# A decoder layer of three mixers: half the output product mixed into the next group's gather, transposes and VectorE's order moved

## The chip, the cores and the metric

The kernel runs on one core of one Trainium2 chip. The time is what one execution takes on the device, in microseconds (us). The kernel before took 445.69 us, the median of three runs (445.33 to 446.03).

## What is computed

A token mixer with a gated scan, a WKV mixer over a given context and a layer of single-row experts follow each other, each with a residual and a layer norm. 8 sequences of 128 tokens, 256 channels. Cut to what matters here:

```python
x = layernorm(x + scan(sigmoid(x Wg + b), tanh(x Wv + b)))
x = layernorm(x + wkv(time_decay, time_first, k=x, v=ctx))
h = silu(x W_up + b_up) W_down + b_down             # 128 values per token
sx, sy = top8(h W_q . keys)                         # two halves, 8 heads, 45 keys each
sc, idx = top8(sx + sy); i = ix * 45 + iy           # 64 of 2048 experts per token
z = silu((h . down_embed[i]) * softmax(sc))
x = layernorm(x + sum_i z_i up_embed[i])
```

## The kernel before

The 1024 tokens are four **groups** of 256, two sequences each, tokens along the free axis. Instructions of each engine stand in the order in which the code below writes them, in one queue per engine that never reorders, and semaphores join the queues. A **round** works on three groups at once: the output end of one group (`experts`), the middle of the next (`mixers`) and the front of the one after (`ahead`). There are three rounds; ahead of them a part fills the pipeline for groups 0 and 1, and behind them a **tail** does the output end of group 3. The third round has no `ahead`.

No row of an embedding table is fetched. For each token, `z` (L102) multiplies `h` with all 2048 rows of the down table, and ScalarE stores the result as three bf16 parts, each part's rest made by a product with a negative identity (`z_rest` L115). The chosen expert's number is split into 128 rows by 16 columns. The row numbers go to a scratch in DRAM (`rows` L312), come back broadcast to all partitions in four quarters of 32 tokens, and VectorE's `row` (L861) makes one-hot matrices of them in place.

In a round, TensorE does in this order (`one_round` L1204):

- **gather** (L1139): for each token and sequence three products of 64 x 16 with the one-hot rows, 768 passes in four quarters, with `mean` and `var` of the second layer norm of `mixers` between them. VectorE masks each quarter's bank with the column one-hot and sums it (L866, L876), and `weigh1`, `weigh2` and `wcols` (L881 to L903) make the weighted columns.
- **up**, **down**, **sim** (L1062 to L1100) of `mixers`; `best` (L772) on VectorE takes the top eight of each head.
- **attn** (L1030) of `ahead`, then eight **spread** banks (L1155) that put each token's weights on a 128 x 16 grid, each turned by a transpose (`turn` L1173) after ScalarE has copied it.
- the **choice stage**: ten `z_step`s of `mixers`, three copies by ScalarE each, and between them the **output product** of `experts` (`outp` L1183): 32 products of f32, 128 x 256, 16 for each of the two sequences. Meanwhile VectorE runs `choose1` to `choose4`, `wkv1` and `wkv2` of `ahead`, and `row` as the broadcasts land. `wkv3` (L763) needs a numerator that GpSimd makes (L399).

The spread needs the one-hot rows turned as well: `turn_rows` (L325) issues four DMA transposes on SyncE's queue, quarters 0 and 1 as soon as their own row is made, 2 and 3 when the gather is over. SyncE also stores the group's output (L335), which ScalarE's first spread copy of the next group waits for (L560), since both use the tile `AT`. GpSimd's queue loads the inputs of coming groups (L389).

## Time and profile before

| what | value |
|---|---|
| runs, median (lowest to highest) | 445.69 us (445.33 to 446.03) |
| profiled execution, its own time | 447.92 us |
| its span, first to last instruction | 446.1 us |
| TensorE busy, share of the span | 356.4 us, 80% |
| VectorE, ScalarE, GpSimd busy | 291.3, 174.7, 37.7 us |
| granted TensorE clock, mean | 0.795 of 2.4 GHz |
| DMA packets, bytes moved | 75783, 43.61 MB |

The profiled execution is 2.2 us above the median of the runs. The granted clock stands at one of two levels, 1.0 or 0.5, in each stretch; the mean over a stretch is what a row shows. "Issue" is time in which an engine waited for nothing that the profile can name. A busy share is an average over stages: which engine sets the end of a stage is read from that stage's rows.

### The profile page before, as it was taken

The page shows a single profiled execution, that of the slowest core. Times are in us where ns is not written, and L with a number is a line of the kernel's source. Part 1 is how long each engine was busy: PE and PEld are TensorE (multiplying, and loading weights), DVE is VectorE, ACT ScalarE, POOL GpSimd, SP SyncE. Part 2 cuts the span into 40 slices and gives each one's busy share as a digit, 9 for nine tenths or more (in the row PEclk, how much of TensorE's full clock was granted, in tenths as well). Part 3 has the DMA queues.
Part 4 walks back from the last instruction along what each step waited for, and adds up shares of the span by engine and source line. Part 5 has one row for each costly group of instructions (what it writes and reads, how often), then busy time and mean ns, then how long its engine had stood idle before and what let it go on. Part 6 is the DMA issues. An engine that isn't in the chain of part 4 may idle for free.

```text
span 446.1 us, 12810 instructions
## 1 busy us (share of the span) xinstructions
PE 356.4 (80%) x5592; PEld 305.7 (69%) x5592; DVE 291.3 (65%) x949; ACT 174.7 (39%) x327; POOL 37.7 (8%) x38
## 2 busy tenths in 40 slices
PE   5440794294899988996899979998999699978885
PEld 4230482263788767995797767987986589878785
DVE  2279546997574489899580799899726972746101
ACT  2351154292012286771203466940134566401520
POOL 7005104001000000060000000130000000000000
PEclk9675589596556998997559989995579899955999
DMA  8900100008918200099219000594090007914600
GB/s 261 343 1 0 47 1 1 1 0 330 243 25 130 62 3 1 17 388 196 46 28 164 2 3 2 199 287 109 4 190 2 3 3 291 254 51 89 107 1 24
DMA packets 75783, 43.61 MB, mean 98 GB/s; under 512 B 68944, under 2 KB 72528, under 8 KB 73424
## 3 DMA queue, kind: packets, MB, share of 16 engines
q1 hardware_dynamic: 74672, 41.21, 37.1%
q0 software_dynamic: 480, 1.57, 1.6%
q8 instruction: 44, 0.72, 0.7%
q10 hardware_dynamic: 576, 0.01, 0.1%
q14 instruction: 11, 0.09, 0.1%
HBM read 24.83 MB, written 1.18 MB: 58 GB/s over the span
## 4 chain that ended last, share of the span: by engine, by line
PE 69%; DVE 15%; issue 6%; DMA 4%; ACT 4%; SPq 1%; DVEq 0%; ACTq 0%
PE bank L1028 50%; PE bank L1199 13%; DVE sidx L784 3%; PE bank L1118 2%; PE bank L1180 2%; DMA oh_row<-oh_row 2%; DVE sval L779 2%; SPq L332 1%; DMA oh_row<-a_scratch 1%; DVE bb L760 1%; DMA wa<-attn_WT 1%; PE bank L1195 1%; DVE wcol L899 1%; DVE rstd L702 1%; DVE y L716 1%
## 5 line engine op out<-in xcount | busy, mean ns | idle before, releaser
L1028 PE MATMUL bank<-Z,oh_row 128*64 128x16 bf16 x3072 | 81.9, 204 | 20.7 <-issue 13.9
L1028 PEld LDWEIGHTS bank<-Z,oh_row 128*64 128x64 bf16 x3072 | 79.6, 149 | 26.8 <-issue 26.6
L1199 PE MATMUL bank<-ue,A 128*128 128x256 f32 x256 | 61.5, 388 | 0.0
L1199 PEld LDWEIGHTS bank<-ue,A 128*128 128x128 f32 x256 | 59.0, 307 | 2.5
L533 ACT CAST Z<-bank 128x512 bf16<-128x512 f32 x96 | 50.3, 598 | 21.8 <-PE bank L1028 16.7
L1028 PE MATMUL bank<-hT,deT 128*128 128x256 f32 x128 | 36.4, 411 | 13.6 <-DVE sidx L784 13.6
L1028 PEld LDWEIGHTS bank<-hT,deT 128*128 128x128 f32 x128 | 31.5, 306 | 16.2 <-issue 15.5
L1028 PE MATMUL bank<-aa,wup 128*128 128x256 f32 x128 | 38.1, 468 | 0.5 <-DVE aa L704 0.5
L1028 PEld LDWEIGHTS bank<-aa,wup 128*128 128x128 f32 x128 | 30.5, 242 | 7.1 <-issue 1.2
L899 DVE TENSOR_TENSOR wcol<-oh_col,w 64x1536 bf16<-64x1536 bf16 x32 | 30.4, 951 | 7.3 <-PE bank L1028 6.9
L864 DVE TENSOR_SCALAR oh_row<-oh_row,row_id 128x4096 bf16<-128x4096 bf16 x16 | 23.9, 1516 | 16.5 <-DMA oh_row<-a_scratch 16.4
L1028 PE MATMUL bank<-y,mean_w 128*128 128x256 f32 x32 | 14.6, 605 | 22.7 <-DVE y L770 14.8
L563 ACT COPY AT<-bank 128x512 f32<-128x512 f32 x32 | 18.6, 588 | 21.3 <-PE bank L1028 21.3
L1028 PEld LDWEIGHTS bank<-y,mean_w 128*128 128x128 f32 x32 | 8.4, 290 | 25.9 <-issue 19.3
L1028 PE MATMUL bank<-xT,wa 128*128 128x256 f32 x64 | 19.2, 467 | 8.6 <-DMA wa<-attn_WT 5.5
L406 POOL TENSOR_TENSOR scr<-scr,vT 128x512 f32<-128x512 f32 x4 | 7.5, 1876 | 205.4 <-ACT scr L489 205.4
L1180 PE MATMUL bank<-ident,AT 128*128 128x128 f32 x128 | 22.8, 306 | 1.4 <-ACT A L567 0.8
L1028 PEld LDWEIGHTS bank<-xT,wa 128*128 128x128 f32 x64 | 15.2, 242 | 12.5 <-DMA wa<-attn_WT 5.5
L1028 PE MATMUL bank<-oh_row,wcol 128*32 128x128 bf16 x768 | 18.8, 258 | 6.0 <-issue 5.5
L784 DVE FIND_INDEX8 sidx<-sval,bank 128x8 uint32<-128x45 f32 x128 | 23.1, 204 | 0.0
L1028 PEld LDWEIGHTS bank<-oh_row,wcol 128*32 128x32 bf16 x768 | 16.2, 155 | 9.8 <-issue 8.0
L554 ACT ACTIVATE wr<-zs 128x64 f32<-128x64 f32 x8 | 2.0, 255 | 53.1 <-DVE zs L884 53.1
(152 smaller groups left out, 530.4 us busy)
## 6 DMA issues: line engine op xcount, KB each, us to landing
oh_row<-a_scratch SPq DMA_DIRECT2D x16, 1024.0 KB, 7.7
ue<-up_embed SPq DMA_DIRECT2D x1, 2048.0 KB, 11.8
wup<-W_upT SPq DMA_DIRECT2D x1, 1024.0 KB, 7.5
deT<-down_embed_T SPq DMA_DIRECT2D x1, 1024.0 KB, 7.2
out<-AT SPq DMA_DIRECT2D x4, 256.0 KB, 3.4
xT<-xT_in POOLq DMA_DIRECT2D x3, 256.0 KB, 7.8
vT<-ctxT_in POOLq DMA_DIRECT2D x3, 256.0 KB, 8.1
wa<-attn_WT SPq DMA_DIRECT2D x1, 512.0 KB, 4.2
```

Source lines behind the costliest of these rows:

```text
L332: sp.dma_start_transpose(oh_rowT[n], oh_row[:, n * QP:(n + 1) * QP, :].rearrange("p t s -> p (t s)")).then_inc(s_ohrT[n], 16)
L406: nc.gpsimd.tensor_tensor(num, ea[:, W:2 * W], vT[:, :, :].rearrange("p k t -> p (k t)"), ALU.mult)
L533: nc.scalar.copy(Z3[:, part, 2 * n:2 * n + 2, :].rearrange("p b t -> p (b t)"), ps_ring[n % 4][:, :]).then_inc(s_zpart[part], 1)
L563: nc.scalar.copy(AT[:, n % 2, :], ps_pair[n % 2][:, :]).then_inc(s_at, 1)
L779: last = nc.vector.max(sval[:, r, hf, h, :], ps[:, h * NK:(h + 1) * NK])
L784: last = nc.vector.max_index(sidx[:, r, hf, h, :], sval[:, r, hf, h, :], ps[:, h * NK:(h + 1) * NK])
L864: nc.vector.tensor_scalar(o, o, row_id[:, 0:1], None, ALU.is_equal).then_inc(s_ohr, 1)
L899: last = nc.vector.tensor_tensor(wcol[rows, n % 2, :, r * NB:(r + 1) * NB, :], oh_col[rows, :, c].unsqueeze(1).broadcast_to([SLOTS, 3, NB, ...
L1028: return nc.tensor.matmul(out_, lhsT, rhs, start=start, stop=stop)
L1118: nc.tensor.matmul(ps_ring[n % 4][:, :], neg_ident[:, :], Z3[:, part, 2 * n:2 * n + 2, :].rearrange("p b t -> p (b t)"), start=False, stop ...
L1180: last = nc.tensor.transpose(ps_turn[:, q * P:(q + 1) * P], AT[:, n % 2, q * P:(q + 1) * P], ident[:, :])
L1199: last = nc.tensor.matmul(ps_out[r][:, 0:D], A[:, r, b, :], ue[:, b, :], start=False, stop=b == NB - 1, skip_group_check=True)
```

## The change

- **Output product.** `outp` in the choice stage does the first sequence's 16 products alone. The second sequence's 16 (`outp_rest`) stand one by one between the pieces of the next group's gather, which is cut into four pieces of 48 passes per quarter; in the tail, two products stand behind each of the first eight pieces. The two layer-norm passes inside the gather move into its third and fourth quarter. The gather's banks change so that the output bank of the second sequence stays free.
- **Output norm.** `out_stats` and `out_norm` move from the end of a round into the next gather, on VectorE and ScalarE, and the store moves with them. On SyncE's queue it stands behind the transposes of quarters 2 and 3.
- **Transposes.** Quarters 0 and 1 wait for all four rows.
- **GpSimd.** In the rounds its numerator goes to VectorE (three more operations in `wkv3`), and the loads of inputs go to SyncE's queue.
- **VectorE.** The column products of the fourth quarter come ahead of the scan; the layer norm of `ahead` comes behind `choose4`; `wkv2` stands between the second and third `row`, `wkv3` behind the fourth. Ahead of the rounds `wkv2(1)` moves from before `best(0, 0)` to behind `choose4(0)`.
- **Spread.** The first two banks come ahead of `attn`, and the layer-norm passes of `ahead` leave the spread for the choice stage.

```diff
@@ SyncE
             def turn_rows(g, n):
                 if n < 2:
-                    sp.wait_ge(s_ohr, g * NQ + n + 1)
+                    sp.wait_ge(s_ohr, g * NQ + NQ)
...
                 turn_rows(experts, 2)
                 turn_rows(experts, 3)
+                if not first_group(experts):
+                    store(experts - 1)
+                if ahead is not None and ahead + 1 < GROUPS:
+                    next_x(ahead + 1)
                 rows(mixers)
                 turn_rows(mixers, 0)
                 turn_rows(mixers, 1)
-                store(experts)
+                if ahead is not None and ahead + 1 < GROUPS:
+                    next_ctx(ahead + 1)
...
             turn_rows(GROUPS - 1, 2)
             turn_rows(GROUPS - 1, 3)
+            store(GROUPS - 2)
             store(GROUPS - 1)
@@ VectorE
+                if isinstance(g, int) and g < 2:
+                    dve.wait_ge(s_num, g * 2 + 2)
+                else:
+                    nc.vector.tensor_tensor(uk, ea[:, 0:W], aa[:, 0:W], ALU.mult)
+                    num_step(g, nc.vector.tensor_tensor(num, ea[:, W:2 * W], flat2(vT), ALU.mult))
+                    num_step(g, nc.vector.tensor_tensor(num, num, uk, ALU.add))
@@ TensorE
+            def outp_rest(g, b):
+                if g >= 0:
+                    last = nc.tensor.matmul(ps_out[1][:, 0:D], A[:, 1, b, :], ue[:, b, :], start=False, stop=b == NB - 1,
+                                            skip_group_check=True)
...
-                gather(experts, 0)
+                for n in range(2):
+                    for piece in range(PIECES):
+                        gather(experts, n, piece)
+                        outp_rest(experts - 1, n * PIECES + piece)
+                gather(experts, 2, 0)
+                outp_rest(experts - 1, 8)
                 mean(mixers, 1)
...
                 sim(mixers, 1)
+                spread(experts, 0)
+                spread(experts, 1)
                 if ahead is not None:
                     attn(ahead)
-                spread(experts, 0)
```

TensorE at the seam of two groups, in the program before: the last passes of the choice stage (L1118 is `z_rest`, L1199 the output product) and the gather (64x16).

```order
L1118 MATMUL bank<-Z,neg_ident 128x512 x2
L1199 MATMUL bank<-ue,A 128x256 x4
L1118 MATMUL bank<-Z,neg_ident 128x512
L1199 MATMUL bank<-ue,A 128x256 x4
L1028 MATMUL bank<-Z,oh_row 64x16 x192
L1028 MATMUL bank<-y,mean_w 128x256 x2
L1028 MATMUL bank<-Z,oh_row 64x16 x192
L1028 MATMUL bank<-sq,mean_w 128x256 x2
L1028 MATMUL bank<-Z,oh_row 64x16 x384
```

The same seam in the changed program (L1166 is `outp_rest`), as far as the first pieces:

```order
L1140 MATMUL bank<-Z,neg_ident 128x512 x3
L1232 MATMUL bank<-ue,A 128x256 x4
L1158 MATMUL bank<-ident,bp 128x128 x2
L1050 MATMUL bank<-Z,oh_row 64x16 x48
L1166 MATMUL bank<-ue,A 128x256
L1050 MATMUL bank<-Z,oh_row 64x16 x48
L1166 MATMUL bank<-ue,A 128x256
```

One product of 256 columns now stands behind every 48 passes of 16 columns; the `mean` stands behind the ninth such piece instead of the fourth.

VectorE in the changed program, behind the `wkv1` of `ahead`: the `row`s (L874), `wkv2` (L761 to L765) and `wkv3` (L770 to L780), whose numerator is L776 to L778.

```order
L874 TENSOR_SCALAR oh_row<-oh_row,row_id 128x4096 x2
L761 TENSOR_TENSOR scr<-scr,vT 128x512
L764 SCALAR_TENSOR_TENSOR aa<-scr 128x512
L765 SCALAR_TENSOR_TENSOR bb<-scr 128x512
L874 TENSOR_SCALAR oh_row<-oh_row,row_id 128x4096 x2
L770 TENSOR_TENSOR scr<-scr,bb 128x512
L771 TENSOR_TENSOR scr<-scr 128x512
L772 RECIPROCAL scr<-scr 128x512
L776 TENSOR_TENSOR scr<-scr,aa 128x512
L777 TENSOR_TENSOR scr<-scr,vT 128x512
L778 TENSOR_TENSOR scr<-scr 128x512
L779 TENSOR_TENSOR scr<-scr 128x512
```

Before, `wkv2` stood ahead of the first two rows and `wkv3` between the second and third; the three numerator operations were GpSimd's.

SyncE's queue at the tail, before (L332 is a transpose, L337 a store; the semaphore `out_normed` says that a group's output is ready):

```order
L332 DMA_TRANSPOSE oh_rowT<-oh_row 128x32x128 [waits onehot_row_ready] x2
L337 DMA out<-AT 128x2x256 [waits out_normed]
L332 DMA_TRANSPOSE oh_row<-oh_row 128x32x128 [waits onehots_turned_quarter0,gathered_ready]
L332 DMA_TRANSPOSE oh_row<-oh_row 128x32x128 [waits onehots_turned_quarter1,gathered_ready]
L337 DMA out<-AT 128x2x256 [waits out_normed]
```

And in the changed program:

```order
L344 DMA_TRANSPOSE oh_rowT<-oh_row 128x32x128 [waits onehot_row_ready] x2
L344 DMA_TRANSPOSE oh_row<-oh_row 128x32x128 [waits onehots_turned_quarter0,gathered_ready]
L344 DMA_TRANSPOSE oh_row<-oh_row 128x32x128 [waits onehots_turned_quarter1,gathered_ready]
L349 DMA out<-AT 128x2x256 [waits out_normed] x2
```

The store of group 2 has moved behind the two transposes that wait for the last gather.

## Rows read from the trace of the kernel before

**Rows 1.** The page's chain that ended last, by engine.

```profile
PE 69%; DVE 15%; issue 6%; DMA 4%; ACT 4%; SPq 1%; DVEq 0%; ACTq 0%
```

**Rows 2.** Windows: stretch, us; busy PE, PEld, DVE, ACT, POOL; PEclk, DMA share, GB/s.

```profile
201.38:231.55 30.17, 23.99 (x777) 22.05 (x776) 22.54 (x36) 3.37 (x8) 1.04 (x1) 0.57 0.55 85
231.55:241.00 9.45, 9.45 (x37) 7.94 (x34) 3.38 (x8) 2.78 (x7) 0.00 (x0) 0.75 1.03 162
...
247.60:269.97 22.37, 18.53 (x437) 15.22 (x436) 20.60 (x140) 14.74 (x27) 0.00 (x0) 0.92 0.01 3
269.97:297.05 27.08, 26.91 (x128) 24.43 (x128) 24.74 (x49) 19.77 (x36) 6.04 (x3) 1.00 0.49 174
297.05:322.97 25.92, 24.06 (x778) 22.06 (x777) 22.75 (x36) 3.36 (x8) 0.00 (x0) 0.58 0.43 77
300.50:301.15 0.65, 0.00 (x1) 0.00 (x0) 0.62 (x2) 0.00 (x0) 0.00 (x0) 1.00 2.03 40
301.15:302.33 1.18, 0.00 (x0) 0.00 (x0) 1.18 (x2) 0.00 (x0) 0.00 (x0) 0.50 0.73 160
383.57:406.98 23.41, 19.66 (x769) 19.05 (x768) 14.47 (x29) 2.05 (x4) 0.00 (x0) 0.64 0.47 92
```

**Rows 3.** Timeline of PE, gather of the second round; start, us, work, idle before.

```profile
201.38 3.39 PE L1028 MATMUL bank<-Z,oh_row 128*64 128x16 bf16 x165
209.12 0.87 PE L1028 MATMUL bank<-Z,oh_row 128*64 128x16 bf16 x27 [4.34 <-issue]
209.92 2.07 PE L1028 MATMUL bank<-y,mean_w 128*128 128x256 f32 x4
...
221.21 10.41 PE L1028 MATMUL bank<-Z,oh_row 128*64 128x16 bf16 x384
```

**Rows 4.** Page's instruction-fetch queue (packets, MB), timeline of SP's queue.

```profile
q8 instruction: 44, 0.72, 0.7%
...
197.51 12.52 SPq L332 DMA_TRANSPOSE oh_rowT<-oh_row  x2
```

**Rows 5.** Timeline of PE, spread stage of the second round.

```profile
258.42 1.03 PE L1028 MATMUL bank<-oh_row,wcol 128*32 128x128 bf16 x48
259.38 0.66 PE L1180 MATMUL bank<-ident,AT 128*128 128x128 f32 x4
261.86 1.13 PE L1028 MATMUL bank<-y,mean_w 128*128 128x256 f32 x4 [1.82 <-DVE y L718]
```

**Rows 6.** Timeline of PE, then of DVE, in the part ahead of the rounds.

```profile
70.11 2.66 PE L1028 MATMUL bank<-score_w,hT 128*128 128x360 f32 x8 [0.72 <-ACT hT L509]
...
72.37 0.69 DVE L756 TENSOR_TENSOR scr<-scr,vT 128x512 f32<-128x512 f32 x1 [2.68 <-ACT scr L487]
...
76.50 0.21 DVE L779 MAX8 sval<-bank 128x8 f32<-128x45 f32 x1
```

**Rows 7.** Timeline of DVE, end of first round; group of the rows (busy, mean ns | idle).

```profile
195.36 4.33 DVE L864 TENSOR_SCALAR oh_row<-oh_row,row_id 128x4096 bf16<-128x4096 bf16 x2
...
201.06 3.35 DVE L767 RECIPROCAL scr<-scr 128x512 f32<-128x512 f32 x1
...
L864 DVE TENSOR_SCALAR oh_row<-oh_row,row_id 128x4096 bf16<-128x4096 bf16 x16 | 23.9, 1516 | 16.5 <-DMA oh_row<-a_scratch 16.4
```

**Rows 8.** Timeline of PE, last group: a stall in its gather, first turn, output.

```profile
388.64 3.11 PE L1028 MATMUL bank<-Z,oh_row 128*64 128x16 bf16 x128 [1.05 <-issue]
...
410.76 1.11 PE L1180 MATMUL bank<-ident,AT 128*128 128x128 f32 x4
...
425.73 1.16 PE L1195 MATMUL bank<-ident,x2keep 128*128 128x128 f32 x8 [0.67 <-ACT A L567]
426.72 14.54 PE L1199 MATMUL bank<-ue,A 128*128 128x256 f32 x64
```

**Rows 9.** Timeline of SP's queue in the tail; page's row of the store.

```profile
406.97 10.40 SPq L332 DMA_TRANSPOSE oh_row<-oh_row  x2
...
out<-AT SPq DMA_DIRECT2D x4, 256.0 KB, 3.4
```

More of the change, by code:

```diff
@@ L410, in wkv3 @@
                 nc.gpsimd.tensor_tensor(num, num, uk, ALU.add).then_inc(s_num, 1)
-            def one_round(experts, mixers, ahead):
-                if ahead is not None:
-                    wkv3(ahead)
-                if ahead is not None and ahead + 1 < GROUPS:
-                    next_x(ahead + 1)
-                    next_ctx(ahead + 1)
-            next_x(1)
             wkv3(0)
-            next_ctx(1)
-            next_x(2)
             wkv3(1)
-            next_ctx(2)
-            for g in range(GROUPS - 1):
-                one_round(g, g + 1, g + 2 if g + 2 < GROUPS else None)
         @block.scalar
@@ L946, in one_round @@
                 best(mixers, 1)
+                wcols(experts, 3)
                 if ahead is not None:
                     scan(ahead)
-                wcols(experts, 3)
-                if ahead is not None:
-                    mean(ahead, 0)
                 choose1(mixers)
@@ L954, in one_round @@
                 if ahead is not None:
-                    var(ahead, 0)
+                    mean(ahead, 0)
                 choose3(mixers)
@@ L958, in one_round @@
                 if ahead is not None:
+                    var(ahead, 0)
                     wkv1(ahead)
-                    wkv2(ahead)
                 row(mixers, 0)
@@ L963, in one_round @@
                 if ahead is not None:
-                    wkv3(ahead)
+                    wkv2(ahead)
                 row(mixers, 2)
                 row(mixers, 3)
+                if ahead is not None:
+                    wkv3(ahead)
                 col(mixers)
-                out_stats(experts, 0)
-                out_stats(experts, 1)
-                out_norm(experts, 0)
-                out_norm(experts, 1)
                 restart()
@@ L989, in _ @@
             wkv1(1)
-            wkv2(1)
             best(0, 0)
@@ L996, in _ @@
             choose4(0)
+            wkv2(1)
+            row(0, 0)
+            row(0, 1)
             wkv3(1)
-            for n in range(NQ):
-                row(0, n)
+            row(0, 2)
+            row(0, 3)
             col(0)
@@ L1008, in _ @@
             weigh1(GROUPS - 1, 0)
+            out_stats(GROUPS - 2, 0)
+            out_stats(GROUPS - 2, 1)
+            out_norms(GROUPS - 2)
+            out_restart()
             weigh2(GROUPS - 1, 0)
+            gather(GROUPS - 1, 2)
+            gather_sum(GROUPS - 1, 2)
             wcols(GROUPS - 1, 0)
             wcols(GROUPS - 1, 1)
-            for n in range(2, NQ):
-                gather(GROUPS - 1, n)
-                gather_sum(GROUPS - 1, n)
+            gather(GROUPS - 1, 3)
+            gather_sum(GROUPS - 1, 3)
             weigh1(GROUPS - 1, 1)
@@ L1066, in up @@
                     pe.wait_ge(s_zpart[2], g * NBANK + BASE)
-                if j >= 2 and not first_group(g):
-                    pe.wait_ge(s_gused, (g - 1) * NQ + j - 1)
+                if j != 2 and not first_group(g):
+                    pe.wait_ge(s_gused, (g - 1) * NQ + (1, 2, 0, 4)[j])
                 pe.wait_ge(s_ln, g * 2 + 2)
@@ L1143, in gather @@
                     pe.wait_ge(s_ast, g * NBANK + BASE)
-                if n == 3:
-                    pe.wait_ge(s_ob, g * PAR + BASE)
                 pe.wait_ge(s_ohr, g * NQ + n + 1)
-                for i in range(QP):
+                for i in range(piece * QP // PIECES, (piece + 1) * QP // PIECES):
                     t = n * QP + i
@@ L1270, in _ @@
             for n in range(NQ):
-                gather(GROUPS - 1, n)
+                for piece in range(PIECES):
+                    gather(GROUPS - 1, n, piece)
+                    if n < 2:
+                        outp_rest(GROUPS - 2, 2 * (n * PIECES + piece))
+                        outp_rest(GROUPS - 2, 2 * (n * PIECES + piece) + 1)
             spread(GROUPS - 1, 0)
```

187 lines of the change are left out of this document (112 added, 75 removed).

## The prediction, before the changed kernel ran

> **What bounds the kernel now.** I read the chain of waits first: TensorE holds 69% of the span, VectorE 15%, "issue" 6% [rows 1]. So the end is TensorE's queue with its gaps, and the windows say stage by stage what lies in it [rows 2]. The reader should see three things there. The choice stage, from 269.97, is full: TensorE works 26.91 of 27.08 us at clock 1.00. The stage from the end of `sim` to it (`attn` and the spread) takes 22.37 with 18.53 busy, so 3.84 are waits. The gathers are the slow places: 30.17 us in round 2 and 25.92 in round 3, at mean clocks 0.57 and 0.58, and 23.41 in the tail. The timeline tells why. A gather pass costs 3.39 / 165 = 20.5 ns before the clock falls, and 10.41 / 384 = 27.1 ns after [rows 3]. The fall follows an idle of TensorE: 4.34 us in round 2 [rows 3]; in round 3 TensorE is idle from 300.50 to 302.33, at clock 1.00 for 0.65 us and at 0.50 for the other 1.18 [rows 2]. Once down, it stays down to the gather's end. The 4.34 is put down to "issue", while SyncE's two transposes run from 197.51 to 210.03 [rows 4] and TensorE resumes at 209.12. I read it as a late instruction fetch: the fetch queue moves 44 packets of 16 KB over the same DMA engines [rows 4].
>
> **The sum, part by part,** against this execution (447.92 us).
>
> *Ahead of the rounds.* `sim` starts at 70.11 and lasts 2.66, so its first half is there at about 71.5. The first top-eight runs at 76.50, since `wkv2` stands ahead of it, itself late for ScalarE (2.68 of idle at 72.37) [rows 6]. Without it `best` starts 5.0 earlier, and the first round with it. The moved work (76.50 - 72.37 = 4.1) lands where VectorE waits for the row numbers' way through DRAM, 16.4 us of idle over four groups, 4.1 each [rows 7]: hidden. If that cover fails, the 4.1 come back. **-5.0** (0.9 to 5.0).
>
> *From the end of sim to the next gather*, round 2: 22.37 + 27.08 = 49.45 [rows 2]. An output product costs 14.54 / 32 = 0.454 [rows 8], and 16 leave: -7.3. The waits of 3.84 go at most: one is the 1.82 for VectorE's `y` [rows 5], whose layer norm moves to the choice stage. That leaves 38.3. ScalarE has 14.74 + 19.77 = 34.5 of its own in this stretch and becomes nearly the bound. The first turn now stands behind two spreads (0.96 each by their starts [rows 5]) and `attn`, with ScalarE's gates ahead of its copy, so some waits come back: 0 to 3.8 (all of them), taken as 1.8, halfway. Makes 40.1: **-9.3** for round 2, and as much for round 1, which has the same stages. Round 3 has no `ahead`, so I count the products alone: **-7.3**.
>
> *The mixed gather of rounds 2 and 3* (round 1 has no group before it, so its gather stays). One piece at the full clock is 48 x 0.0205 + 0.454 = 1.44. Nine take 12.9; then `mean` wants `y`. VectorE's path from the gather's start: second row, `wkv2`, two more rows, `wkv3`, `y`. Rows cost 1.52 in the mean [rows 7], three are 4.6; `wkv2`'s three operations at 0.69 [rows 6] are 2.1; `wkv3` has the reciprocal, 3.35 [rows 7], and six at 0.69 with GpSimd's three (4.1); `y` 0.7. That is 14.8, a wait of 1.9. With rows at 4.33 / 2 = 2.17 [rows 7] it is 3.8; with the row numbers late, more; I take 2.0. Round 3's idle of 0.65 + 1.18 = 1.83 ended with the clock down [rows 2], so I take it down behind this wait. A half-clock product costs between 0.454 x 2.07 / 1.13 = 0.83 (by `mean` at either clock [rows 3, 5]) and 0.91 (double); I take 0.89. Seven pieces at 48 x 0.0271 + 0.89 = 2.19 make 15.3, the two layer-norm passes 4.1. Sum 12.9 + 2.0 + 15.3 + 4.1 = 34.3: **+4.1** against 30.17, **+8.4** against 25.92. `up` runs as today.
>
> *The tail's gather.* Eight pieces with two products: 8 x (0.98 + 0.91) = 15.1; 384 passes at 27.1 ns, 10.4; and a stall as today's of 1.05 [rows 8]. 26.5 against 23.41: **+3.1** (with a stall of 4.34, +6.4; with the clock up throughout, 2.5 less).
>
> *The tail's spread.* ScalarE's first spread copy waits for the store of group 2, since both use `AT`; so does all behind it on ScalarE, and TensorE's turn for that copy. The store now stands on SyncE behind the two transposes that start at the gather's end T = 406.97 and hold the queue 10.40, and lands 3.4 after issue [rows 9]: T+13.8. The first turn, today at 410.76 = T+3.8 [rows 8], comes at T+14.4 with a copy of 0.6. Behind it stand eight turns at some 0.6 and six spreads at 0.96: 10.4 at the full clock, 12.4 with a part at half, and 1.7 of copies and gaps to the output's first pass: T+28.5, against 425.73 = T+18.7 [rows 8]. **+9.8**; at the full clock +7.8, with today's stretch behind the turn unshortened +10.6. In the rounds SyncE has the same order, but turns there come behind `up`, `down`, `sim` and `attn`, 9.45 and more [rows 2] behind the gather's end, where the store lands at T+13.8: nothing.
>
> *Rest.* The transposes of quarters 0 and 1 start later and end later; the spreads that read them come some 17 us behind the gather, while a transpose takes 12.52 / 2 [rows 4]: 0. What fetch stall goes or comes with them is in the first rival. GpSimd's work leaves; its cost beside VectorE was the difference between rows at 2.17 and 1.52, in the sum above already. SyncE's loads of inputs fill a queue that waits anyway: 0.
>
> Sum: -5.0 - 9.3 - 9.3 - 7.3 + 4.1 + 8.4 + 3.1 + 9.8 = -5.5. This execution is 2.2 above the median; against 445.69 it gives **440** us.
>
> By the Trainium skill ("TensorE: Matmul & The Clock Gate", "HAM oscillation — how this bites in real kernels"), the clock falls where compute bursts are shorter than the waits for data between them. The wait of 2 behind nine pieces of work is not such a pattern, and by that rule the clock would hold, the second rival, 421. The trace speaks against it: in round 3 the clock fell in 1.83 us of idle behind 3.45 of passes and 27 of full work [rows 2].
>
> **The rivals.**
> 1. *A fetch stall in the first pieces (slower).* The choice stage's end is dense in broadcasts, and a stall in the gather's first passes is in today's rows twice: 4.34 in round 2, 1.05 in the tail [rows 3, 8]. If it brings the clock down there, all sixteen pieces run at half: 1.05 + 16 x 2.19 + 4.1 = 40.2, `y` no longer waited for; 5.9 over the forecast in each of two rounds: 452. It decides from 5.5 / (2.19 - 1.44) = seven more pieces at half clock on. If the tail's eight pieces run so too, 8 x (1.30 + 1.78 - 1.89) = 9.5 more: 461. For it: a product loses 0.44 us to the half clock, more than the 48 passes beside it (0.32). Against it: the transposes of quarters 0 and 1, in whose time the 4.34 stall fell, now start when all rows are made, into the gather instead of ahead of it, and with 0.454 between pieces fetch has more time.
> The Trainium skill ("Runtime: NRT & Kernel Launch", "Instruction fetch mechanics") holds fetch for mostly hidden at each 16 KiB block. By that neither the 1.05 in the tail nor this rival would exist; the 4.34 speaks against it.
> 2. *The clock holds.* The products fill the array between the thin passes, and the 2 us wait may not suffice. Then a round's gather is 16 x 1.44 + 2 x 1.13 + 2.0 = 27.3, 7.0 less, and `up` runs at full clock: 9.45 us at a mean of 0.75 [rows 2] is 7.1, 2.4 less. In one of the two rounds: 431; in both: 421. For it: in the choice stage, where such products stand between short work, the clock is 1.00 throughout [rows 2]. Against it: it fell in both gathers today.
> 3. *The change doesn't do what it says:* the store's wait in the tail does not bind (say the store gets out ahead). Then 9.8 go: 430. But a queue is served in its order, so I give it 0.01.
>
> **How the numbers follow.** Forecast (the clock falls about the wait for `y`, in both rounds): 0.49, its own range 434 to 447 (the -5.0 and the waits at their bounds, the tail's spread at +7.8 to +10.6). The clock holds in one round: 0.19; in both: 0.17. The slower rival: 0.14. The store that does not bind: 0.01. Predicted time 440. The range from 422 to 452 leaves out the slow rival with the tail, and the holding clock together with waits at their low ends. Within 0.2%, 0.9 us, which is about what a measurement of this kernel can tell from no change, lies only the upper part of the forecast's own range: 0.06. Faster 0.77 (0.40 of the forecast, 0.36 of the holding clock, 0.01), slower 0.17 (0.14 of the first rival, 0.03 of the forecast's upper edge).
>
> **What would show it.** Right: the first round's gather starts near 102.7 instead of 107.65; sim's end to the next gather takes about 40; TensorE waits some 2 us for VectorE behind the ninth piece, with a granted clock of 1.00 ahead of it and 0.50 behind; in the tail TensorE stands about 10 us between its second spread and the first turn, ended by ScalarE, which waits for a DMA. Wrong: mixed gathers of 27 (rival 2) or of 40 (rival 1); a tail turn at T+4; a stretch behind sim that stays near 49, which would mean that ScalarE or VectorE is the bound there.

## The result, and the profile after

The changed kernel takes 428.96 us (median of 4 runs, 428.0 to 430.72) against 445.86 for the kernel before, run beside it (445.33 to 447.46). The ratio is 0.962, 95% interval 0.958 to 0.966. It is faster by 16.9 us where 5.5 were forecast: the time lies in the range, the size does not fit. The profiled execution spans 426.0 us, 20.1 less than the one before; the profiled pair differs by 3 us more than the medians, since the one before lies 2.1 above its median and this one 1.0 below.

The page of the changed kernel, its part on the chain by engine and its row of the granted clock in 40 slices:

```profile
PEclk9775579596557999999999999999998999965999
...
PE 67%; DVE 10%; ACT 10%; DMA 5%; issue 5%; SPq 3%; DVEq 0%; ACTq 0%
```

From the fourteenth slice on the clock is at 9 or more nearly throughout: the two gathers of rounds 2 and 3 no longer show in it. VectorE's part of the chain went from 15% [rows 1] to 10%; ScalarE's rose to 10%.

The windows of the changed kernel, in the columns of [rows 2]: the first gather; from the end of `sim` in round 1 to the gather of round 2, and that gather; from the end of `sim` in round 2 to the gather of round 3, and that gather; the tail's gather, and the stretch from it to the output's first pass.

```profile
101.58:129.70 28.12, 25.37 (x776) 23.35 (x776) 19.46 (x22) 2.84 (x6) 0.00 (x0) 0.50 0.67 164
...
145.01:185.38 40.37, 37.42 (x531) 31.71 (x530) 37.47 (x179) 32.04 (x60) 0.00 (x0) 1.00 0.23 89
185.38:215.40 30.02, 30.02 (x809) 25.52 (x809) 24.59 (x34) 3.75 (x8) 0.00 (x0) 1.00 0.53 114
...
229.22:269.54 40.32, 37.37 (x532) 31.66 (x532) 37.49 (x180) 32.04 (x60) 0.00 (x0) 1.00 0.21 81
269.54:299.55 30.01, 30.01 (x809) 25.52 (x808) 24.57 (x34) 3.74 (x8) 0.00 (x0) 1.00 0.52 108
...
350.86:378.76 27.90, 26.61 (x801) 24.14 (x800) 15.44 (x30) 3.66 (x7) 0.00 (x0) 0.93 0.51 104
378.76:405.63 26.87, 14.56 (x417) 12.15 (x416) 7.18 (x12) 9.58 (x18) 0.00 (x0) 0.69 0.47 90
```

Both mixed gathers are full: TensorE works 30.02 of 30.02 us, at clock 1.00. In the same 30 us round 2 now does sixteen output products that it did not do before.

Stage by stage against the forecast, from the spans of the two profiled executions (us; a plus is time lost):

| stage | forecast | measured |
|---|---|---|
| start of the first gather | -5.0 | -6.1 |
| first gather | 0 | 0.0 |
| `up` to `sim`, rounds 1, 2, 3 | 0 | -0.8, -2.2, -2.7 |
| end of `sim` to the next gather, rounds 1, 2, 3 | -9.3, -9.3, -7.3 | -9.1, -9.1, -6.6 |
| gather of round 2 | +4.1 | -0.2 |
| gather of round 3 | +8.4 | +4.1 |
| gather of the tail | +3.1 | +4.5 |
| from there to the output's first pass | +9.8 | +8.1 |
| sum | -5.5 | -20.1 |

The difference of 14.6 is that of the two mixed gathers (8.6) and of `up` to `sim` behind them (4.9), with 1.1 left from all other stages together. The two large ones hang on the clock: the wait and the half-clock pieces of the forecast did not come, and `up` runs at the full clock.

TensorE in the second round's gather, timeline (start, us, work, idle before): the first piece and its product, the ninth, `mean`, and `up`.

```profile
185.38 1.11 PE L1050 MATMUL bank<-Z,oh_row 128*64 128x16 bf16 x48
186.43 0.81 PE L1166 MATMUL bank<-ue,A 128*128 128x256 f32 x2
187.17 1.11 PE L1050 MATMUL bank<-Z,oh_row 128*64 128x16 bf16 x48
...
199.74 1.13 PE L1050 MATMUL bank<-Z,oh_row 128*64 128x16 bf16 x48
200.80 0.81 PE L1166 MATMUL bank<-ue,A 128*128 128x256 f32 x2
201.44 1.03 PE L1050 MATMUL bank<-y,mean_w 128*128 128x256 f32 x4
...
215.40 7.19 PE L1050 MATMUL bank<-aa,wup 128*128 128x256 f32 x32
```

A piece takes 187.17 - 185.38 = 1.79 us, not 1.44: the 48 passes 1.05, and the product 0.74 where it was 0.454 in the tail [rows 8]. Nine pieces take 16.06. VectorE has `y` ready before that, which its timeline shows (the rows, two of `wkv2`'s operations, `y`):

```profile
183.08 2.48 DVE L874 TENSOR_SCALAR oh_row<-oh_row,row_id 128x4096 bf16<-128x4096 bf16 x2
...
186.20 1.23 DVE L764 TENSOR_TENSOR_SCAN aa<-scr 128x512 f32<-128x512 f32 x1
187.34 1.20 DVE L765 TENSOR_TENSOR_SCAN bb<-scr 128x512 f32<-128x512 f32 x1
188.58 2.48 DVE L874 TENSOR_SCALAR oh_row<-oh_row,row_id 128x4096 bf16<-128x4096 bf16 x2
...
198.59 0.69 DVE L780 TENSOR_TENSOR y<-scr,x 128x512 f32<-128x512 f32 x1
```

`y` is there at 199.28, 13.9 us behind the gather's start; `mean` asks for it at 201.44. In this gather TensorE never waits and no "issue" stall appears. `up` behind it then takes 215.40 to 222.43, 7.0 us instead of 9.4 [rows 2].

The tail shows the other large term as it was forecast. TensorE (second row ScalarE) from the first spread to the output:

```profile
380.47 2.79 PE L1050 MATMUL bank<-oh_rowT,wcol 128*32 128x128 bf16 x96 [1.70 <-DVE AT L882]
392.43 1.11 PE L1213 MATMUL bank<-ident,AT 128*128 128x128 f32 x4 [9.18 <-ACT AT L559]
...
405.63 1.16 PE L1228 MATMUL bank<-ident,x2keep 128*128 128x128 f32 x8 [0.67 <-ACT A L563]
```

```profile
391.80 1.07 ACT L559 COPY AT<-bank 128x512 f32<-128x512 f32 x2 [10.11 <-DMA out<-AT]
```

ScalarE's copy waits 10.11 us for the store of group 2, and TensorE 9.18 for the copy. The first turn stands 13.7 us behind the gather's end (forecast 14.4), where it was 3.8 [rows 8].

### The profile page after: what moved, and what is told of

It reads as the page before. It is cut to its first block, busy times and chain, and to the rows that moved or that the text cites. A ratio compares the mean times of both kernels' runs of the same rounds, so it can differ in the third digit from the quotient of the medians.

```text
span 426.0 us, 12817 instructions
## 1 busy us (share of the span) xinstructions
PE 344.2 (81%) x5592; PEld 288.3 (68%) x5592; DVE 288.7 (68%) x955; ACT 173.1 (41%) x328; POOL 18.8 (4%) x26
## 4 chain that ended last, share of the span: by engine, by line
PE 67%; DVE 10%; ACT 10%; DMA 5%; issue 5%; SPq 3%; DVEq 0%; ACTq 0%
PE bank L1050 45%; PE bank L1232 8%; PE bank L1166 8%; PE bank L1213 4%; ACT Z L529 3%; SPq L344 2%; DMA xT<-xT_in 2%; PE bank L1140 2%; DVE sidx L794 1%; DMA oh_row<-a_scratch 1%; ACT AT L559 1%; ACT scr L518 1%; DMA wa<-attn_WT 1%; PE bank L1228 1%; DVE sval L789 1%
## 5 line engine op out<-in xcount | busy, mean ns | idle before, releaser
L1050 PEld LDWEIGHTS bank<-Z,oh_row 128*64 128x64 bf16 x3072 | 69.5, 130 | 20.8 <-issue 20.8
L1050 PE MATMUL bank<-Z,oh_row 128*64 128x16 bf16 x3072 | 75.1, 207 | 9.5 <-DVE oh_row L874 5.5
L1232 PE MATMUL bank<-ue,A 128*128 128x256 f32 x160 | 38.2, 389 | 0.0
L1166 PE MATMUL bank<-ue,A 128*128 128x256 f32 x96 | 34.9, 462 | 0.0
L1050 PE MATMUL bank<-aa,wup 128*128 128x256 f32 x128 | 32.2, 411 | 0.5 <-DVE aa L708 0.5
L874 DVE TENSOR_SCALAR oh_row<-oh_row,row_id 128x4096 bf16<-128x4096 bf16 x16 | 20.1, 1283 | 14.5 <-DMA oh_row<-a_scratch 14.5
L1050 PEld LDWEIGHTS bank<-aa,wup 128*128 128x128 f32 x128 | 26.1, 207 | 5.5 <-issue 1.2
L1050 PE MATMUL bank<-y,mean_w 128*128 128x256 f32 x32 | 11.4, 491 | 19.1 <-DVE y L780 14.8
L1213 PEld LDWEIGHTS bank<-ident,AT 128*128 128x128 f32 x128 | 14.4, 148 | 18.0 <-ACT AT L559 10.4
L789 DVE MAX8 sval<-bank 128x8 f32<-128x45 f32 x128 | 15.0, 195 | 15.9 <-issue 15.8
L1166 PEld LDWEIGHTS bank<-ue,A 128*128 128x128 f32 x96 | 24.0, 305 | 1.9
L706 DVE RECIPROCAL rstd<-rstd 128x256 f32<-128x256 f32 x8 | 14.0, 1751 | 15.5 <-ACT rstd L468 15.5
L1050 PEld LDWEIGHTS bank<-xT,wa 128*128 128x128 f32 x64 | 14.4, 231 | 13.1 <-DMA wa<-attn_WT 5.5
```

The costliest lines, as they stand in the source:

```text
L706: (first_step, mix_step)[n](g, nc.vector.reciprocal(rstd[:, :], rstd[:, :]))
L789: last = nc.vector.max(sval[:, r, hf, h, :], ps[:, h * NK:(h + 1) * NK])
L874: nc.vector.tensor_scalar(o, o, row_id[:, 0:1], None, ALU.is_equal).then_inc(s_ohr, 1)
L1050: return nc.tensor.matmul(out_, lhsT, rhs, start=start, stop=stop)
L1166: last = nc.tensor.matmul(ps_out[1][:, 0:D], A[:, 1, b, :], ue[:, b, :], start=False, stop=b == NB - 1, skip_group_check=True)
L1213: last = nc.tensor.transpose(ps_turn[:, q * P:(q + 1) * P], AT[:, n % 2, q * P:(q + 1) * P], ident[:, :])
```

## The experiments

Two theories of the gathers were open. **A:** the products among the passes hold the clock, by their work. **B:** the clock holds since the transposes of quarters 0 and 1 no longer run into the first passes, so that no stall comes. And one was my own: **Y**, a wait for `y` brings the clock down to the gather's end. Each experiment starts from the changed kernel unless it says otherwise. "Before" is the kernel before, run on the same chip beside it. The changed kernel was not run again with them, and the kernel before took 444.75 to 446.65 on their chips (445.86 beside the change), so a distance to the change's 428.96 is uncertain by 1 to 2 us.

### The products out of the gathers

```diff
                     for piece in range(PIECES):
                         gather(experts, n, piece)
-                        outp_rest(experts - 1, n * PIECES + piece)
...
                 outp(experts, 0)
+                outp(experts, 1)
                 z_step(mixers, 4)
                 z_step(mixers, 5)
...
```

> The changed kernel with all 32 output products of a group in the choice stage and none in a gather; transposes, GpSimd, VectorE and the rest stay as changed. Theory A (the products among the passes hold the clock): the granted clock falls to 0.5 in the gathers of rounds 2 and 3 as it did before the change; these gathers take 24 to 30 us without any products in them (30.0 with sixteen), up takes 2 us more each, the choice stages 7.2 us more each, the tail's gather some 4 less: about 441 to 449. Theory B (the clock holds since the transposes stand behind all rows, so that no issue stall comes in the first passes): the gathers run at clock 1.0 and take about 19 us, 11 less each, the tail's 20 at most: 3 x 7.2 - 2 x 11 - 8, so about 420.

It took 442.67 us (before 444.75; ratio 0.996, 0.992 to 1.000). Windows of the gathers of rounds 2 and 3, then TensorE's timeline in round 2's:

```profile
191.60:217.81 26.21, 23.87 (x777) 21.82 (x777) 22.06 (x29) 2.93 (x6) 0.00 (x0) 0.60 0.55 94
280.51:306.66 26.15, 23.80 (x777) 21.75 (x776) 22.05 (x29) 2.93 (x6) 0.00 (x0) 0.59 0.51 84
```

```profile
191.60 3.34 PE L1050 MATMUL bank<-Z,oh_row 128*64 128x16 bf16 x163
195.88 3.29 PE L1050 MATMUL bank<-Z,oh_row 128*64 128x16 bf16 x128 [0.94 <-issue]
200.43 4.28 PE L1050 MATMUL bank<-Z,oh_row 128*64 128x16 bf16 x141 [1.26 <-issue]
```

The clock falls again, to means of 0.60 and 0.59, behind stalls of 0.94 and 1.26 us that stand 128 passes apart. So the transposes' order alone does not hold it: B in its plain form is out, and some 14 of the change's 16.9 us go with the mixing. But the trace does not say that the products hold the clock by their work either: with them, the stalls are gone as well. At the full clock 128 bare passes take 2.6 us (20.5 ns each); with a product behind each 48 they take 4.8 (1.79 a piece).

### The transposes of quarters 0 and 1 as before

```diff
                 if n < 2:
-                    sp.wait_ge(s_ohr, g * NQ + NQ)
+                    sp.wait_ge(s_ohr, g * NQ + n + 1)
```

> The changed kernel with the transposes of quarters 0 and 1 waiting for their own row alone, as before the change. Theory A (the products hold the clock): an issue stall of up to 4.3 us can come back in the first passes, but the clock stays at 1.0 behind it or rises again within the gather; time 429 to 436. Theory B (the order of the transposes holds it): the stall is back and the clock falls in both mixed gathers, whose remaining pieces run at half clock, 16 x 2.19 + 4.1 = 39 us and more instead of 30; up takes 2 us more: 429 + 2 x (9 + 2) = 451 or more.

It took 453.49 us, slower than before (444.75; ratio 1.024, 1.016 to 1.032), with all products still among the passes. TensorE in round 3, and SyncE's transposes there:

```profile
286.05 1.10 PE L1050 MATMUL bank<-Z,oh_row 128*64 128x16 bf16 x47
288.01 0.20 PE L1050 MATMUL bank<-Z,oh_row 128*64 128x16 bf16 x1 [0.86 <-issue]
...
289.25 1.45 PE L1050 MATMUL bank<-Z,oh_row 128*64 128x16 bf16 x48
...
291.79 1.45 PE L1050 MATMUL bank<-Z,oh_row 128*64 128x16 bf16 x48
```

```profile
279.71 13.47 SPq L344 DMA_TRANSPOSE oh_rowT<-oh_row  x2
```

Started ahead of the gather (at 280.70) instead of 5.7 us into it, the transposes bring the stall back, after 191 passes, and the clock is down from the fifth piece on. A piece then takes 291.79 - 289.25 = 2.54 us. The gather takes 35.9 us in round 2, where the clock returns after 13 us, and 40.0 in round 3. A alone is out too: products do not hold the clock against 0.86 us of idle. The slower rival of the forecast had priced this gather at 40.2.

Idle is not the whole of it either. In this run's tail the bare half of the gather begins at 390.99 (TensorE, then windows on both sides of the fall):

```profile
390.99 4.09 PE L1050 MATMUL bank<-Z,oh_row 128*64 128x16 bf16 x192
```

```profile
386.00:394.20 8.20, 8.20 (x273) 7.41 (x274) 3.73 (x12) 1.10 (x2) 0.00 (x0) 1.00 0.02 4
394.25:395.05 0.80, 0.80 (x34) 0.78 (x29) 0.35 (x1) 0.78 (x3) 0.00 (x0) 0.50 0.00 0
```

TensorE works 8.20 of 8.20 us, the last 3.2 of them on bare passes, and the clock is down at 394.25, ahead of the next stall (0.25 us, which ends at 395.33). In the tail of the run with an early `mean`, below, it falls at 405.7, 4.6 us into bare passes with 0.14 of idle in all, and 2.8 ahead of their first stall. And the changed kernel idles from 150.45 to 151.99, at its first turn, with the clock at 1.00 then and behind it. What is left for the gathers is that **two things bring the clock down there, a stall among the thin passes and bare passes by themselves, and it takes both parts of the change to have neither**: the late transposes and the products. How much of the products' part is their work and how much the time that they give between two stalls, no run separates.

### The late transposes alone, in the kernel before

```diff
                 if n < 2:
-                    sp.wait_ge(s_ohr, g * NQ + n + 1)
+                    sp.wait_ge(s_ohr, g * NQ + NQ)
```

> The kernel before with one edit: the transposes of quarters 0 and 1 wait for all four rows. Theory (late transposes and products among the passes are both needed; without products the passes outrun the instruction fetch and stalls of about 1 us come anyway): the 4.34 us stall of round 2 shrinks to 1 or 1.5, the clock still falls in each gather, gathers of 25 to 27 us; time 441 to 446. Rival (the order of the transposes alone holds the clock): gathers of 20 us in rounds 2 and 3, up 2 us shorter each: 425 or less.

447.01 us against 446.65 (ratio 1.003, 0.999 to 1.007): no difference. Its TensorE in round 2:

```profile
201.86 3.39 PE L1028 MATMUL bank<-Z,oh_row 128*64 128x16 bf16 x165
205.80 0.88 PE L1028 MATMUL bank<-Z,oh_row 128*64 128x16 bf16 x27 [0.55 <-issue]
206.61 2.07 PE L1028 MATMUL bank<-y,mean_w 128*128 128x256 f32 x4
208.61 5.29 PE L1028 MATMUL bank<-Z,oh_row 128*64 128x16 bf16 x192
```

The stall of 4.34 us [rows 3] has shrunk to 0.55, as the theory has it, and the clock falls all the same: 192 passes behind it take 5.29. (The profiled execution, at 450.18, is 3.2 above the median.) The part that the other half of the change needs is worth nothing by itself.

### A wait for y, made on purpose

```diff
                     for piece in range(PIECES):
                         gather(experts, n, piece)
                         outp_rest(experts - 1, n * PIECES + piece)
+                        if n * PIECES + piece == 5:
+                            mean(mixers, 1)
                 gather(experts, 2, 0)
                 outp_rest(experts - 1, 8)
-                mean(mixers, 1)
```

> The changed kernel with mean behind the sixth piece of a mixed gather instead of the ninth, 10.7 us behind the gather's start, where y comes at 13.9: a wait of some 3.2 us for VectorE is made in each mixed gather. The prediction's step (a wait for y of 1.8 us and more brings the clock down to the gather's end): 3.2 + 10 pieces x 0.75 + 2.3 for the two norms and 2.4 for up, 15 per round, 459. Rival (the mixed gather regains the clock within a few pieces): 3.2 + 2 to 3 per round, 440 or so. Second rival (products keep it up through the wait): 2 x 3.2, 435.

455.28 us (before 445.38; ratio 1.022, 1.016 to 1.028). TensorE in round 2, and the gather's window:

```profile
196.25 1.13 PE L1050 MATMUL bank<-Z,oh_row 128*64 128x16 bf16 x48
...
201.36 2.05 PE L1050 MATMUL bank<-y,mean_w 128*128 128x256 f32 x4 [3.23 <-DVE y L780]
203.33 1.45 PE L1050 MATMUL bank<-Z,oh_row 128*64 128x16 bf16 x48
...
205.87 1.45 PE L1050 MATMUL bank<-Z,oh_row 128*64 128x16 bf16 x48
```

```profile
187.30:230.13 42.83, 39.60 (x810) 30.43 (x809) 24.52 (x34) 4.04 (x9) 0.00 (x0) 0.66 0.38 83
```

This is theory Y at work: 3.23 us of wait behind six full pieces, the clock down, and every later piece at 2.54 to the end. The median loses 26 us in two rounds (the profiled execution, at 460.7, is 5 above it). So the forecast's consequence was right, and its condition was not met. A wait of 2.0 behind nine pieces, as forecast, was not made; nearest to it is an "issue" stall of 1.28 us behind the ninth piece in the trace of the run with GpSimd's numerator, below, and the clock is at 0.50 from there to the gather's end as well. In the Trainium skill ("TensorE: Matmul & The Clock Gate", "HAM oscillation — how this bites in real kernels") the clock falls in a kernel whose bursts of work are shorter than the waits for data between them. Here one wait behind 10.8 us of work was enough, and ten mixed pieces did not bring the clock back.

### The store ahead of the tail's transposes

```diff
+            store(GROUPS - 2)
             turn_rows(GROUPS - 1, 2)
             turn_rows(GROUPS - 1, 3)
-            store(GROUPS - 2)
             store(GROUPS - 1)
```

> The changed kernel with one edit: in the tail the store of group 2 stands ahead of the two transposes on SyncE. Theory (the tail's spread waits for that store behind the transposes): the first turn comes about 4 us behind the gather's end instead of 13.7, the stretch from the gather's end to the output's first pass goes from 26.9 us back to some 18.8, and the time falls by 8, from 429 to 421. Rival (another wait, for the weighted columns or for the turned one-hot rows, stands right behind it): the stretch stays above 23 and the time falls by under 4.

420.95 us (before 444.75; ratio 0.948, 0.942 to 0.954), 8.0 less than the change. TensorE's first spread, first turn and output in the tail:

```profile
380.28 2.79 PE L1050 MATMUL bank<-oh_rowT,wcol 128*32 128x128 bf16 x96 [1.15 <-DVE AT L882]
383.00 1.12 PE L1213 MATMUL bank<-ident,AT 128*128 128x128 f32 x4
...
397.82 1.16 PE L1228 MATMUL bank<-ident,x2keep 128*128 128x128 f32 x8 [0.68 <-ACT A L563]
```

The turn follows the spread without a wait, and the output's first pass stands 17.5 us behind the first spread's start instead of 25.2. The wait was the store's, and only small ones stand behind it: one of 0.53 us for a turned quarter, whose transpose now follows the store, and an "issue" stall of 1.23. The gather's end to the output's first pass takes 18.7 us, as expected.

### The products in pairs

```diff
-                for n in range(2):
-                    for piece in range(PIECES):
-                        gather(experts, n, piece)
-                        outp_rest(experts - 1, n * PIECES + piece)
+                for n in range(2):
+                    for half in range(2):
+                        gather(experts, n, 2 * half)
+                        gather(experts, n, 2 * half + 1)
+                        two(2 * n + half)
...
```

`two(k)` issues products 2k and 2k + 1.

> The changed kernel with the sixteen products of a mixed gather in eight pairs, each behind 96 passes, instead of singly behind 48. Theory C (a product among passes costs 0.74 instead of 0.45 because its first f32 weights load cannot hide behind a pass of 16 columns, once per change of kind): a pair costs 1.19 as in the tail, eight changes of 0.29 go in each of two rounds, 30.0 becomes 27.7 per gather, and the time falls by 4.6 to about 424.4. Rival (each product costs 0.74 there, paired or not): 429. Second rival (96 thin passes in a row let the clock fall): the gathers take 33 us or more, 435 or above.

426.38 us (before 444.75; ratio 0.960, 0.954 to 0.966). TensorE in round 3:

```profile
269.66 1.26 PE L1166 MATMUL bank<-ue,A 128*128 128x256 f32 x4
270.85 2.04 PE L1050 MATMUL bank<-Z,oh_row 128*64 128x16 bf16 x96
...
287.89 1.60 PE L1050 MATMUL bank<-Z,oh_row 128*64 128x16 bf16 x72 [0.59 <-issue]
289.42 1.94 PE L1166 MATMUL bank<-ue,A 128*128 128x256 f32 x4
```

A pair takes 270.85 - 269.66 = 1.19 us, 0.595 a product, and the gather of round 2 falls to 28.0. So 0.29 of a single product's 0.74 is the price of the change of kind, once per clump. A weights load of these products takes 305 ns in the changed kernel:

```profile
L1166 PEld LDWEIGHTS bank<-ue,A 128*128 128x128 f32 x96 | 24.0, 305 | 1.9
```

That it is the first of these loads which finds no pass long enough to hide behind fits the size, but only the size was measured. The 96 bare passes leave less time between two stalls: one of 0.59 is there, and the clock falls behind it (a pair at 1.94) and is back 3.5 us later (292.99). The two gathers take 28.0 and 29.6 instead of 30.0 each, 2.4 us of the expected 4.6; the medians differ by 2.6, which by itself would not be clear of the chips' differences.

### wkv2 ahead of the first top-eight, as before

```diff
             wkv1(1)
+            wkv2(1)
             best(0, 0)
...
             choose4(0)
-            wkv2(1)
             row(0, 0)
```

> The changed kernel with wkv2 of group 1 back ahead of the first top-eight in the part ahead of the rounds. Theory (the top-eight waited behind it and nothing else): the first gather starts 5 to 6 us later, near 107, all else equal, 429 + 5.5 = 434.5. Rival (the earlier start is lost again in round 1): under 432.

435.25 us (before 446.65; ratio 0.973, 0.967 to 0.979), 6.3 more than the change; the first gather starts at 107.35 instead of 101.58. This part is worth about what the table shows (6.1), and none of it is lost again.

### GpSimd's numerator back

```diff
-            wkv3(0)
-            wkv3(1)
+            for g in range(GROUPS):
+                wkv3(g)
...
-                if isinstance(g, int) and g < 2:
-                    dve.wait_ge(s_num, g * 2 + 2)
-                else:
-                    nc.vector.tensor_tensor(uk, ea[:, 0:W], aa[:, 0:W], ALU.mult)
...
+                dve.wait_ge(s_num, g * 2 + 2)
```

> The changed kernel with wkv3's numerator of groups 2 and 3 on GpSimd again, as before. y is ready 2 us before TensorE asks for it behind the ninth piece (199.3 against 201.4 in round 2). Theory (GpSimd beside VectorE only stretches the rows, and the slack takes it): the rows go from 1.24 back to some 2.17 each where GpSimd runs, the first row ends up to 1 us later and the gather starts with it; 429 to 432. Rival (rows and numerator both late make TensorE wait for y, and the clock falls behind that wait): 2 x 8, 440 or more. Second rival (VectorE is the tighter engine, and 2 us off it help): 427 or less.

432.95 us (before 446.65; ratio 0.966, 0.961 to 0.972), 4.0 more than the change, a little over what the theory allowed. The intervals of the two ratios overlap, so even the 4 us are not clear of the chips' differences, and its profile is of an execution of 450.05, far from the median. What that trace does show is VectorE's path: two rows take 4.38 us beside GpSimd instead of 2.48, and `y` comes 14.8 us behind the gather's start instead of 13.9, still ahead of `mean`. What the idle GpSimd is worth, and which wait it spares, stays open.

### Three that missed: idle work against the clock, and another tail

All three start from the two edits that gained, together:

> The changed kernel with both edits that gained by themselves: the store of group 2 ahead of the tail's transposes (-8.0) and the products of the mixed gathers in eight pairs (-2.6). If they add, 429 - 10.6 = 418.4; if a stall of half a microsecond in a paired gather brings the clock down oftener, 420 to 425.

417.99 us (417.59 to 418.77; before 446.65; ratio 0.934, 0.929 to 0.939). They add as expected, and it has the lowest median of all versions here.

The first gather still runs at 0.50 throughout, behind a wait of 5.5 us for its first row. The next two kernels fill that wait with matmuls that nobody reads:

```diff
+                if first_group(experts):
+                    filler(24)
                 for n in range(2):
```

> The version with the store moved and paired products (418.0), and 24 idle-time matmuls of 512 columns, whose result nobody reads, on TensorE ahead of the first round's gather, where it waits 5.7 us for the first row and the clock is at 0.5. Theory (that wait alone puts the first gather at half clock, but thin passes without products lose the clock to issue stalls again): the gather starts at clock 1.0, falls at the first or second stall, 26 us instead of 28.2: 416. Rival (the clock holds once it is up): 19 to 21 us and up 1.5 less: 409. Second rival (they delay the first pass): 419 or more.

426.94 us (before 445.38; ratio 0.958, 0.953 to 0.964): 9 us lost. TensorE at the first gather:

```profile
102.10 2.85 PE L1050 MATMUL bank<-Z,oh_row 128*64 128x16 bf16 x137 [0.30 <-DVE oh_row L874]
108.23 8.24 PE L1050 MATMUL bank<-Z,oh_row 128*64 128x16 bf16 x295 [3.29 <-issue]
```

The passes start at the full clock (20.8 ns each) and run into a stall of 3.29 us, where the change had one of 1.64 behind passes of 27.8 ns. No gain in that gather, then. In round 2 the clock falls behind a stall of 0.72, and the paired gather needs 37.6 us; the 24 fillers, 48 instructions with their weights loads, have moved the later stalls to other passes.

```diff
                 def two(k):
+                    if first_group(experts):
+                        filler(3)
```

> As the one before, with three more such matmuls behind each 96 passes of the first round's gather. They give the instruction fetch time, 0.7 us per 96 passes, and cost 8 x 0.7. Theory (stalls come from passes that outrun the fetch, and the clock falls from stalls): no stall over 0.3 us, clock 1.0, a gather of 768 x 0.022 + 5.6 + 2.2 = 24.7 instead of 28.2, up 1.5 less: 418 - 5 = 413. Rival (stalls come whatever stands between, since a block of instructions takes the same time under the broadcasts of that stage): the clock falls as before, 28 + 5 = 33 us: 423.

439.53 us (432.02 to 441.21; before 445.38; ratio 0.989, 0.984 to 0.995). Its trace is of the fastest execution, 432.02. A stall of 1.99 stands in the first gather after 134 passes in spite of the fillers, and stalls of 0.85 and 1.11 in the paired gathers of rounds 2 and 3. The theory as I wrote it, that more time between the passes ends the stalls, fails in the first gather: its first stall does not yield to it.

Where it stands is telling, though: after 160 matmuls of that gather in the change, after 137 with 24 fillers ahead of it, and after 137 again with three of them fillers (134 passes). Counted in TensorE's instructions as the traces list them, matmuls and weights loads, all 89 "issue" stalls above 0.15 us in the gathers of the fourteen traces stand at one place of every 256, the 185th to the 195th. (A few records can be missing from a trace, so the count drifts.) So where a stall can come is fixed by the instruction count. Whether it comes depends on more: in the mixed gathers products and late transposes ended it, here fillers did not.

```diff
                 for piece in range(PIECES):
                     gather(GROUPS - 1, n, piece)
-                    if n < 2:
-                        outp_rest(GROUPS - 2, 2 * (n * PIECES + piece))
-                        outp_rest(GROUPS - 2, 2 * (n * PIECES + piece) + 1)
+                    if n < 3 and (n * PIECES + piece) % 3 != 2:
+                        pair = n * PIECES + piece - (n * PIECES + piece) // 3
+                        outp_rest(GROUPS - 2, 2 * pair)
+                        outp_rest(GROUPS - 2, 2 * pair + 1)
```

> The version with the store moved and paired products (418.0); in the tail the eight pairs stand behind the first two of each three pieces of three quarters instead of behind all pieces of two. Theory (with fewer bare passes in a row the clock of the tail's gather lasts to its end, and the first spreads and turns run at full clock): gather and the stretch behind it 2 to 3 us shorter, 415 to 416, less what the later norm of group 2 and its store take back. Rival (the store, now later, becomes the wait of the first turn again): 418 or more.

422.54 us (416.94 to 425.09; before 445.38; ratio 0.943, 0.934 to 0.953). In its tail:

```profile
361.24 1.03 PE L1166 MATMUL bank<-ue,A 128*128 128x256 f32 x4 [1.31 <-issue]
362.20 1.46 PE L1050 MATMUL bank<-Z,oh_row 128*64 128x16 bf16 x48
```

Behind a stall of 1.31 us after 96 bare passes the clock is down in the middle of the gather, where the version with eight pairs in two quarters had no stall until its bare half. TensorE then also waits 3.82 us for VectorE ahead of the first spread, 1.22 in that version; the first turn does not wait for the store, so the rival's reason is out, though its 418 or more is met. Its lowest run is below the version it starts from, its median 4.5 above: as a version it is worse, for lack of margin.

## Why the prediction was wrong

- **The step that failed:** "One piece at the full clock is 48 x 0.0205 + 0.454 = 1.44. Nine take 12.9; then `mean` wants `y`", with `y` at 14.8 and so a wait of 2.0. The piece takes 1.79, nine take 16.1, `y` is there at 13.9, and there is no wait. The term that was mis-sized is the product among passes, 0.74 and not 0.454: taken from a row where products follow products, and used where each follows passes (the 48 passes, 1.05 and not 0.98, add a little). By itself the product's error costs 16 x 0.29 = 4.6 us per round. By what it decided it gave back more, since without a wait the clock stays up: with the wait made on purpose the same gather takes 42.8 instead of 30.0, and `up` starts at half clock.
- **The second piece of the same step:** VectorE's path, 13.9 where I reckoned 14.8. That it came so near is luck, since its terms were wrong both ways. The second row was almost over when the gather began (-1.4), and two rows take 2.4 and not 3.0 with GpSimd idle, the group's mean still holding rows beside GpSimd (-0.6). But `wkv2` takes 3.1 and not 2.1 (+1.0): two of its operations are scans of 1.2 each, and the 4.1 that the prediction gives the same work ahead of the rounds held them too, at 1.2 and 2.2. With the piece right, `y` would have been in time even at 14.8; with this path alone right, a wait of 1.0 us would have stayed.
- **Right as a mechanism:** that a wait for `y` brings the clock down to the gather's end (the run with an early `mean`, whose wait was 3.23 and not 2.0). Its price was too low: a half-clock piece takes 2.54, not 2.19.
- **The rivals.** The holding clock in both rounds, at 0.17, is what happened, but 421 was the price with the cheap piece; with gathers of 30.0 for 27.3 it is 421 + 2 x 2.7 = 426.4. In the stages of the table that comes to -18.9, against -20.1 measured; the median lies 2.6 above 426.4 because the medians differ by 3 us less than the profiled pair. So the time lies in the range by luck: with the clock held and the piece as I priced it, 421 is below the range, and the dearer piece brought it back in. The rival's reason, that the products fill the array, is not separated from the other, that they leave no stall. The slower rival is real: it comes back with the early transposes alone. Both reasons that I gave against it decided, the later start of the transposes and the time between the pieces, and neither is enough without the other.
- **Right in size:** the part ahead of the rounds (-5.0, measured -6.1), the stretch from `sim` to the gather (-9.3, measured -9.1 twice; TensorE's waits there come to 2.95, 1.53 of them at its first turn for ScalarE's gates, where 1.8 was kept, and its work is 0.7 less than I reckoned), the store behind the transposes (+9.8, measured +8.1, and 8.0 came back when it was moved).
- **Missed small:** the tail's gather +4.5 for +3.1. Its pairs cost 1.19 instead of 0.91, eight times, 2.2 us; part of it came back, since the clock held into the bare half (192 passes in 3.92 us).
- **The reading of "issue" as a late fetch.** It was argued from 4.34 us beside the transposes. The count above bears it out: the gathers' stalls recur at one place of every 256 TensorE instructions, and the fetch queue's 44 packets [rows 4] stand against 5592 matmuls and as many weights loads, one packet for 254. No trace shows a fetch ending a stall, so it stays an inference. The Trainium skill ("Runtime: NRT & Kernel Launch", "Instruction fetch mechanics") holds fetch for mostly hidden. If these stalls are the fetch, that does not hold for bare passes, where 0.94 and 1.26 us stand 128 passes apart. A stall of 3.71 us in the third round's spread (3.69 before the change) is not at that place of the count and stays unexplained.

## What to carry to other kernels

A price depends on the neighbours: a product behind products cost 0.454 us here, and the same one alone among short passes 0.74, so take its row from the place that looks like the new place. Where a forecast turns on which of two engines is late by a microsecond, price both paths from rows under the new conditions before saying which case is the likeliest, and give the other case its full chance. And an edit that is worth nothing alone (the late transposes) can be what the other needs: test the two apart and together.

## What was not expected of the hardware

- The granted clock fell behind an idle of 0.59 us in a gather of 96 bare passes per pair, and not behind 0.19 and 0.24 us in the same kernel's other round. It fell without any idle after 3.2 us of bare passes (early transposes, tail), and stayed up through 1.54 us of idle ahead of the changed kernel's first turn.
- Down inside a mixed gather, it came back after 3.5 us in one case (pairs, 0.59 of idle), 13 us in another (early transposes, round 2), and not within the 28.8 us to the gather's end in a third (early `mean`). The first has pairs behind 96 passes; the other two have the same mix, single products behind 48.
- With single products in the gathers, two transposes take 10.64 us of SyncE's queue when they start inside the gather and 13.47 to 14.48 when they start 1 us ahead of it, and TensorE stalls only beside the latter (1.40 and 0.86). Without products their time does not decide: in the kernel before, 10.97 us of transposes in round 3 stand beside a stall of 1.83.
